# The instruction lists of a decoder layer's four engines in a new order

**Profile.** One profiled execution on the slowest core, in us unless ns is written; L12 is line 12 of the kernel. 1 busy time (PEld: TensorE's weight loads), 2 busy tenths in 40 slices (PEclk: granted clock), 3 DMA queues, 4 the chain that ended last, 5 costly groups with the idle time before them and its releaser, 6 DMA issues.

```text
span 146.7 us, 1394 instructions; the slowest of 8 cores (141.5 to 146.7 us)
## 1 busy us (share of the span) xinstructions
PE 101.8 (69%) x438; PEld 66.8 (45%) x438; DVE 113.6 (77%) x202; ACT 52.9 (36%) x126; POOL 67.7 (46%) x72
## 2 busy tenths in 40 slices
PE   5897699999999990979579979995700291020581
PEld 5684376888657660768367424443100040020350
DVE  0506699929598999964799898899799959999921
ACT  3141404434749886296030110037400330182230
POOL 6551016313977738050466560600697054186820
PEclk9998857858888886557857888886555557555555
DMA  4999999990000000000000000000000000000002
GB/s 111 236 300 290 332 366 335 328 335 18 2 0 7 0 0 0 0 0 0 0 0 0 0 0 4 0 0 0 0 0 0 2 0 0 0 0 0 0 0 71
DMA packets 2023, 10.05 MB, mean 68 GB/s; under 512 B 224, under 2 KB 480, under 8 KB 1120
## 3 DMA queue, kind: packets, MB, share of 16 engines
q1 hardware_dynamic: 2016, 9.96, 21.6%
HBM read 9.70 MB, written 0.26 MB: 68 GB/s over the span
## 4 chain that ended last, share of the span: by engine, by line
DVE 45%; PE 37%; DMA 9%; issue 3%; POOL 1%; SPq 1%; ACT 1%; DVEq 0%
PE bank L582 13%; DMA ffn_raw<-up_w 9%; PE bank L684 7%; DVE xn L874 5%; DVE res L1029 5%; PE bank L605 3%; PE bank L704 3%; PE bank L628 3%; PE bank L743 2%; DVE kq L976 2%; DVE wv_raw L975 2%; PE bank L766 2%; DVE kq L959 2%; DVE row_min L884 2%; DVE T L881 2%
## 5 line engine op out<-in xcount | busy, mean ns | idle before, releaser
L582 PE MATMUL bank<-xnT,wkq_raw 128*128 128x256 f32 x64 | 20.0, 474 | 1.7 <-DMA wkq_raw<-wkq 1.0
L346 POOL TENSOR_TENSOR ffn_raw<-ffn_raw,w_s 128x1024 bf16<-128x1024 bf16 x6 | 11.6, 1927 | 13.3 <-DVE ffn_raw L959 13.3
L704 PE MATMUL bank<-ctx_sb,xn2T 128*128 128x512 f32 x32 | 17.2, 699 | 0.0
L582 PEld LDWEIGHTS bank<-xnT,wkq_raw 128*128 128x128 f32 x64 | 14.7, 239 | 4.8 <-DMA wkq_raw<-wkq 1.4
L336 POOL TENSOR_TENSOR w_y<-w_y,w_m 128x1024 f32<-128x1024 f32 x6 | 13.7, 2287 | 6.2 <-DVE w_m L956 6.2
L322 POOL TENSOR_TENSOR kq_prod<-kq 128x256 f32<-128x256 f32 x8 | 6.5, 807 | 20.1 <-ACT kq L503 20.1
L293 POOL TENSOR_TENSOR ln_rstd<-ln_var,minus_half 128x1 f32<-128x1 f32 x6 | 3.4, 574 | 23.0 <-DVE ln_var L870 21.8
L339 POOL TENSOR_TENSOR ffn_raw<-w_y,w_m 128x1024 bf16<-128x1024 f32 x6 | 12.8, 2132 | 0.5
L898 DVE TENSOR_REDUCE w_s<-ffn_raw 128x128 f32<-128x2048 f32 x3 | 6.8, 2282 | 6.8 <-DMA ffn_raw<-gate_w 4.3
L719 PE MATMUL bank<-ident_b,ffn_raw 128*128 128x128 bf16 x48 | 5.4, 281 | 9.2 <-ACT kq L466 8.7
L704 PEld LDWEIGHTS bank<-ctx_sb,xn2T 128*128 128x128 f32 x32 | 7.0, 222 | 8.6 <-issue 8.2
(11 more groups left out here) (152 smaller groups left out, 230.4 us busy)
## 6 DMA issues: line engine op xcount, KB each, us to landing
wkq_raw<-wkq SPq DMA_DIRECT2D x4, 512.0 KB, 12.2
ctx_sb<-ctx_t SPq DMA_DIRECT2D x2, 1024.0 KB, 26.0
ffn_raw<-gate_w SPq DMA_DIRECT2D x1, 1024.0 KB, 9.0
ffn_raw<-up_w SPq DMA_DIRECT2D x1, 1024.0 KB, 13.3
ffn_raw<-down_w SPq DMA_DIRECT2D x1, 1024.0 KB, 16.9
wv_raw<-wv_down SPq DMA_DIRECT2D x1, 1024.0 KB, 19.4
wo_sb<-wv_up SPq DMA_DIRECT2D x1, 1024.0 KB, 23.4
x_all<-x SPq DMA_DIRECT2D x1, 258.0 KB, 3.0
```

What stands on the lines that cost most here:

```text
L346: nc.gpsimd.tensor_tensor(blocks_of(q), blocks_of(q), spread(w_s[:, n, S8, nb]), ALU.mult).then_inc(w_done, 1)
L582: m = nc.tensor.matmul(dst, w[:, c], xnT[:, c], start=(c == 0), stop=(c == EC - 1))
L704: m = nc.tensor.matmul(y_ps[q], xn2T[:, h, c], ctx_sb[:, 2 * q:2 * q + 2, c], start=(c == 0), stop=(c == EC - 1))
```

**Timings so far.**

| | before |
|---|---|
| time, median of 3 runs | 148.08 us (146.62 to 148.25) |
| the profiled execution | 148.53 us, its span 146.7 us |
| cores in it | 141.5 to 146.7 us |
| TensorE matmul busy | 101.8 us (69%) |
| VectorE busy | 113.6 us (77%) |
| ScalarE busy | 52.9 us (36%) |
| GpSimd busy | 67.7 us (46%) |
| chain that ended last | VectorE 45%, TensorE 37%, DMA 9%, issue 3% |

**Computes.**

```python
# attention, 16 heads of 64; only the DIAGONAL of the softmax is used
scores = triu(K @ Q.T / 8), zeros set to the lowest float
attn = softmax(scores)
v = diag(attn) * (inputs @ WV_down)            # per head
x = x + inputs + mean_over_heads(v @ WV_up)     # inputs = layernorm(x)
# a layer chosen for each token, of 8
x = x + layernorm(x)[s] @ ctx[layer_idx[s]].T
# feed-forward, x and the weights rounded to 4-bit values, a scale for each block of 16
h = silu(q(x) @ q(gate_w).T) * (q(x) @ q(up_w).T)
x = x + q(h) @ q(down_w).T
```

**Change tried.** No instruction is added, taken away or altered. The calls at the end of each engine's function stand in a new order. On GpSimd and VectorE the rounding of the weights (`weight_round`, `weight_floor`, `weight_clip`, `weight_scales`) is placed differently among the softmax, the attention and the norms; on TensorE the first maxima stand ahead of the first scores, all value projections ahead of the attention's transpose, and two cross products of half 0 ahead of half 1's attention; in the tail the calls of the two halves of the hidden layer alternate otherwise.

```diff
@@ -375,40 +375,39 @@
             nc.gpsimd.tensor_copy(ident_b[:], ident[:]).then_inc(const_done, 1)
             rstd(0, 0)
             rstd(0, 1)
+            product(0)
             find_layers()
-            product(0)
             product(1)
+            attention_residual()
             product(2)
             product(3)
-            attention_residual()
+            weight_round(0)
             product(4)
             product(5)
+            weight_round(1)
             product(6)
-            weight_round(0)
+            weight_scale(0)
             product(7)
-            weight_scale(0)
-            weight_round(1)
             weight_round(2)
             weight_scale(1)
             rstd(1, 0)
             weight_scale(2)
+            weight_quotients(4)
             weight_round(3)
-            weight_quotients(4)
+            weight_round(4)
             rstd(1, 1)
             weight_quotients(5)
             rstd(2, 0)
             weight_scale(3)
+            weight_scale(4)
             rstd(2, 1)
-            weight_round(4)
             weight_round(5)
-            weight_scale(4)
             weight_scale(5)
             hidden_round(0)
             hidden_scale(1, 0)
             hidden_scale(0, 0)
             hidden_round(1)
             hidden_scale(0, 1)
-
         @block.scalar
         def _(act):
             def copy_tokens():
@@ -501,72 +500,71 @@
             def project(k):
                 act.wait_ge(qk_full, k + 1)
                 nc.scalar.mul(kq[:, k], qk_ps[k % 2], QK_SCALE).then_inc(kq_ready, 1)
-
             copy_tokens()
             project(0)
-            copy_head_rows()
             project(1)
             copy_scores0(0)
+            project(2)
             copy_scores0(1)
-            project(2)
             project(3)
+            project(4)
+            weight_magic(0)
             exp0(0)
             copy_scores0(2)
             copy_scores0(3)
-            project(4)
             project(5)
-            weight_magic(0)
             project(6)
+            weight_magic(1)
+            project(7)
             exp0(1)
-            project(7)
+            copy_scores0(4)
             exp0(2)
+            copy_scores0(5)
             exp0(3)
-            copy_scores0(4)
-            copy_scores0(5)
-            weight_magic(1)
             copy_scores0(6)
-            copy_value(0)
             copy_scores0(7)
             exp0(4)
-            weight_magic(2)
+            exp0(5)
             copy_scores1(0)
             copy_scores1(1)
-            exp0(5)
+            copy_value(0)
+            exp0(6)
+            exp0(7)
+            copy_head_rows()
             copy_value(1)
-            exp0(6)
-            diagonal_exp(0)
-            exp0(7)
             exp1(0)
             copy_scores1(2)
             copy_scores1(3)
+            copy_value(2)
+            diagonal_exp(0)
+            weight_magic(2)
+            copy_value(3)
+            copy_attnT(0)
             exp1(1)
-            copy_attnT(0)
-            copy_value(2)
-            copy_value(3)
+            weight_magic(3)
             exp1(2)
             exp1(3)
+            copy_weights(0)
             diagonal_exp(1)
-            weight_magic(3)
-            copy_weights(0)
+            copy_xn2T(0)
             copy_attnT(1)
-            copy_xn2T(0)
-            copy_weights(1)
             weight_magic(4)
             copy_xn2T(1)
+            weight_magic(5)
+            copy_weights(1)
             x_magic(0)
-            weight_magic(5)
             copy_weights(2)
             copy_xqT(0)
+            x_magic(1)
+            copy_weights(3)
             silu(0, 0)
-            copy_weights(3)
-            x_magic(1)
+            copy_xqT(1)
             silu(0, 1)
-            copy_xqT(1)
+            copy_weights(4)
             silu(1, 0)
             silu(1, 1)
             hidden_magic(0, 0)
             hidden_magic(1, 0)
-            copy_weights(4)
             hidden_magic(1, 1)
             copy_weights(5)
             hidden_magic(0, 1)
@@ -574,7 +572,6 @@
             copy_hqT(1, 0)
             copy_hqT(1, 1)
             copy_hqT(0, 1)
-
         @block.tensor
         def _(pe):
             def weigh(dst, w):
@@ -781,69 +778,68 @@
             project(0)
             project(1)
             project(2)
+            diagonal(0)
+            spread_maxima(0)
+            diagonal(1)
+            spread_maxima(1)
             scores0(0)
-            spread_maxima(0)
-            spread_maxima(1)
             project(3)
             project(4)
+            project(5)
             scores0(1)
-            diagonal(0)
-            diagonal(1)
+            project(6)
             diagonal(2)
+            project(7)
+            scores0(2)
             diagonal(3)
-            project(5)
+            scores0(3)
+            spread_maxima(2)
+            value(0)
             diagonal(4)
-            project(6)
+            scores1(0)
             diagonal(5)
-            project(7)
-            diagonal(6)
-            scores0(2)
-            value(0)
-            scores0(3)
-            diagonal(7)
-            scores1(0)
-            spread_maxima(2)
             value(1)
             scores1(1)
+            diagonal(6)
+            diagonal(7)
             value(2)
+            value(3)
             transpose_attention(0)
-            value(3)
             spread_attention(0)
+            project_values(0)
             transpose_weights(0, (attnT_ready[0], 1))
-            project_values(0)
+            transpose_xn2(0)
+            cross(0, 0)
+            cross(0, 1)
             transpose_attention(1, (wt_copied, 1))
             spread_attention(1)
+            cross(0, 2)
+            project_values(1)
+            cross(0, 3)
+            transpose_xn2(1)
             transpose_weights(1, (attnT_ready[1], 1))
-            transpose_xn2(0)
-            project_values(1)
-            cross(0, 0)
-            cross(0, 1)
-            cross(0, 2)
-            transpose_xn2(1)
-            cross(0, 3)
             cross(1, 0)
             cross(1, 1)
             cross(1, 2)
             cross(1, 3)
             transpose_weights(2, (wt_copied, 2))
             transpose_x(0, (wt_copied, 3))
+            gate_up(0, 0)
             transpose_weights(3, (xqT_ready[0], 1))
-            gate_up(0, 0)
+            transpose_x(1, (wt_copied, 4))
             gate_up(0, 1)
-            transpose_x(1, (wt_copied, 4))
+            transpose_weights(4, (xqT_ready[1], 1))
             gate_up(1, 0)
             gate_up(1, 1)
-            transpose_weights(4, (xqT_ready[1], 1))
             transpose_weights(5, (wt_copied, 5))
             transpose_hidden(0, 0, (wt_copied, 6))
             transpose_hidden(1, 0)
+            transpose_hidden(1, 1)
             down(0, 0)
-            transpose_hidden(1, 1)
             down(1, 0)
             transpose_hidden(0, 1)
             down(1, 1)
             down(0, 1)
-
         @block.vector
         def _(dve):
             steps = [0]
@@ -1094,87 +1090,86 @@
             for h in range(HALVES):
                 normalise(0, h, x_in[:, h], xn[:, h])
             weight_amax(0)
-            input_scales()
             weight_amax(1)
-            softmax0(0)
             weight_max(0, 2)
             weight_scales(0, 2)
             weight_quotients(0)
+            softmax0(0)
             weight_quotients(1)
             weight_floor(0)
+            weight_amax(2)
             softmax0(1)
-            weight_amax(2)
+            weight_floor(1)
             weight_clip(0)
+            weight_quotients(2)
             softmax0(2)
+            softmax0(3)
+            weight_max(2, 1)
+            softmax1(0)
+            weight_scales(2, 1)
             copy_diagonal()
-            weight_floor(1)
-            weight_quotients(2)
-            softmax0(3)
+            input_scales()
             shift_diagonal(0)
-            softmax1(0)
-            weight_max(2, 1)
-            weight_floor(2)
+            weight_clip(1)
+            scale_down_reciprocals()
             attention_weights(0)
             weight_quotients(3)
+            weight_floor(2)
+            scale_values(0, 0)
+            scale_values(0, 1)
             softmax1(1)
-            weight_clip(1)
-            scale_values(0, 0)
+            add_attention(0)
+            shift_diagonal(1)
+            normalise(1, 0, res[:, 0], xn2[:, 0])
             weight_clip(2)
-            scale_values(0, 1)
-            shift_diagonal(1)
             attention_weights(1)
-            add_attention(0)
+            weight_floor(3)
+            weight_floor(4)
             scale_values(1, 0)
-            normalise(1, 0, res[:, 0], xn2[:, 0])
+            select_layers(0, 0)
             scale_values(1, 1)
-            weight_floor(3)
-            weight_scales(2, 1)
-            scale_down_reciprocals()
-            select_layers(0, 0)
+            select_layers(0, 1)
```

(27 more changed lines are left out.)

**Forecast.** No single engine was taken to bound the kernel, but a relay of VectorE, TensorE and short hand-offs. Terms 5.0 + 1.5 + 1.5 - 0.8 = 7.2 us, shaved to 6, gave 142.0 us, range 138.0 to 146.0.

**After the run.** Run time went down by 6.4%.

The kernel takes 138.63 us (median, 137.8 to 139.82) where the one before takes 148.07 us in the same comparison. The ratio is 0.936, with a 95% interval of 0.919 to 0.953: faster, by 9.4 us. The profiled executions show 137.8 us after (span 136.0 us) and 148.53 us before (span 146.7 us). All kernels here were timed in three comparisons, in which the kernel before took 148.07, 148.32 and 148.42 us, so that their medians can be set beside each other to some tenths of a us. Each time is the median of all runs, and in some of these one die's cores had a lower granted clock than the other's: in one of the four runs of the kernel after, and in three of four with the value projection put back.

The account below looks back on a forecast made before the run.

Parts of the forecast that it names:

- the first mechanism: Before the second half's gate and up products, VectorE's tiny block-scale operations wait for GpSimd's rounding pass; about 5.0 us leave.
- two terms of the sum: The sum's gains were 5.0 us for the second half's block scales, 1.5 for hidden scales, 1.5 for the attention hand-off.
- The collision's size: Second half's block scales: VectorE operations of 1.59, 2.04 and 1.98 us wait for GpSimd; about 5.0 us leave the relay.
- The hidden scales: On VectorE, the hidden scales have the same hit, 1.85 us, of which some 1.5 us should go.
- The attention hand-off: Last value projection moved ahead of the attention transpose: output projection about 3.5 us earlier, only 1.5 us counted at the end.
- drawing half 0's cross products ahead: On TensorE, half 0's cross products now split half 1's attention, one reason the hand-off counts only 1.5 us at the end.
- strongest counter-case: GpSimd passes hit VectorE's small operations elsewhere, four or five times 1.8 us; ends at 150 us; slower by over 1%: 0.06.
- the moved value projection: TensorE's last value projection, 3.73 us, now runs in TensorE's idle time, bringing the output projection about 3.5 us forward.
- the tail: In the hidden layer's tail, half 1's clip waits for more VectorE work, a cost of 0.8 us.
- elsewhere: Collisions appearing at unnamed places, for which the 7.2 us sum was shaved to 6.
- the maxima: First scores wait for the maximum of the second weight: 1.2 us of TensorE idle, hidden by later waits.

**Why the kernel became faster, and where the forecast was right and wrong.**

The forecast was 142.0 us, 138.0 to 146.0; the kernel takes 138.63 us where it took 148.07. The direction and the first mechanism were right. The time lies only 0.6 us above the low end, because the gain, forecast as 6 us, was 9.4 us, and two terms of the sum were too small. That it stayed inside the range is in part luck: costs that the sum did not have, or had too small, took back some of what these terms missed.

**The main cause** is that GpSimd no longer rounds late weight pieces while VectorE makes the second half's norm and block scales. With only this moved in the kernel before, the time fell from 148.32 to 141.48 us, 6.8 us. With this put back into the kernel after, together with a like hit of 1.86 us on the hidden scales, it rose from 138.63 to 145.95 us, 7.3 us. In the profile, operations on 128x16 elements that took 1.59, 2.04 and 1.98 us take 0.23, 0.17 and 0.17 us, and in the run with the collision restored each long operation ends within 0.15 us of the end of a 2.1 us GpSimd pass.

The Trainium skill, "SBUF — State Buffer", section "Who interferes with whom", says why: VectorE and GpSimd have one pair of ports in common, which one instruction holds to its end while the other engine waits in full. By that section a reduction on trn2 never takes the pair, while `tensor_scalar` in its fast modes and operations with two SBUF inputs can. The trace agrees: the reduction between the hits took 0.42 us under a running pass, and the `TENSOR_SCALAR` next to it 1.59 us.

**The collision's size, forecast 5.0 us, was too small.** The sum took the three scale operations and left out the norm right before them, which had the same hit: 2.20 us before, 0.41 us after. VectorE's timeline of the kernel before has it in this row.

```profile
104.46 2.20 DVE L874 TENSOR_SCALAR xn<-res,ln_mv,ln_rstd 128x256 f32<-128x256 f32 x1 [0.66 <-POOL ln_rstd L293]
```

The norm gives back 1.79 us and the three scale operations 1.36, 1.87 and 1.81 us, 6.8 us in all, as the run with this alone measured.

**The hidden scales, forecast 1.5 us, were right in size.** Their stretch fell from 4.05 to 2.42 us, 1.6 us. It stayed at 4.05 us in the run that moved only the rounding, and was 4.05 us again in the run with the collision restored, whose clips let a GpSimd pass fall on them.

**The attention hand-off, forecast 1.5 us at the end, was the largest miss.** The last norm's statistics start 5.3 us earlier (102.97 to 97.69); in the run that moved only the rounding they start at 102.26. Part of these 5.3 us is the main cause in another place, which the forecast did not name. In the kernel before, GpSimd's passes of an earlier weight piece also held two operations that make the attention weights of half 0 (the first 128 tokens), and another, from 72.20 to 74.13, held the norm behind half 0's attention. VectorE's timeline of the kernel before, GpSimd's of the same kernel, and VectorE's of the kernel after:

```profile
54.03 2.04 DVE L1004 TENSOR_TENSOR dg_t<-dg_t 128x16 f32<-128x16 f32 x1
56.31 1.98 DVE L1008 TENSOR_TENSOR dg_t<-dg_t,attn 128x16 f32<-128x16 f32 x1
72.27 2.00 DVE L874 TENSOR_SCALAR xn<-res,ln_mv,ln_rstd 128x256 f32<-128x256 f32 x1
```

```profile
53.91 2.13 POOL L336 TENSOR_TENSOR w_y<-w_y,w_m 128x1024 f32<-128x1024 f32 x1 [3.50 <-DVE w_m L956]
56.12 2.14 POOL L339 TENSOR_TENSOR ffn_raw<-w_y,w_m 128x1024 bf16<-128x1024 f32 x1
```

```profile
55.37 0.17 DVE L1000 TENSOR_TENSOR dg_t<-dg_t 128x16 f32<-128x16 f32 x1 [1.66 <-ACT dg_t L452]
65.23 0.41 DVE L870 TENSOR_SCALAR xn<-res,ln_mv,ln_rstd 128x256 f32<-128x256 f32 x1 [0.38 <-POOL ln_rstd L293]
```

All three long operations lie on the chain that ended last in the kernel before, and TensorE stood idle 3.90 us until the weights came. In the kernel after the same three take 0.17, 0.17 and 0.41 us, 5.3 us less, of which a wait of 1.66 us for ScalarE takes part back. No run undid this alone, so its share is read from the traces and not measured.

Two steps of the forecast failed here. One was the claim that drawing half 0's cross products ahead costs half 1 what it gains. In the new order they fill the time in which TensorE would wait for half 1's attention, and VectorE selects layers meanwhile. With the crosses together again the kernel took 143.76 us, 5.1 us more, and TensorE stood 4.6 us before that attention. The forecast's strongest counter-case, four or five new hits of GpSimd's passes on small operations, came true twice, on half 1's attention weights (1.92 and 1.57 us); they cost TensorE nothing in the kernel after, as the crosses run meanwhile. The other failed step was pricing the moved value projection by order alone: with it put back, the kernel took 143.59 us, 5.0 us more, of which its own time is 2.4 us. In the four slower cores this was followed by an output projection of 5.65 to 6.65 us, not 4.46 us, and in one of them by a granted clock of 0.54, near the lower level of 1.2 GHz, where the kernel after has 0.81. Filling the idle gap of 1.9 us with seven products whose result is never read brought the time down to 141.78 us, but the projection was back at 4.46 us in only three of the six cores that are not at full clock. The Trainium skill, "TensorE: Matmul & The Clock Gate", section "What's actually happening", puts it so: "the default state is throttled, and activity releases the throttle." The runs agree in part: three of the filled cores had 0.81 in that stretch, and three had 0.66 to 0.71 with the gap filled. What else lowers the clock there stays open.

These two costs do not add up. The last norm's statistics start 5.3 us earlier with everything moved, and each of the two, undone alone, costs 5.0 or 5.1 us. One reason can be seen: in the kernel before, TensorE transposed half 1's attention weights at 70.09 us without a wait, so there was no gap for the crosses to fill; the gap comes with half 0's earlier hand-off. At the end, everything but the rounding is worth 2.9 us (141.48 to 138.63), the hidden scales and the costs below included. Seen from the other side it is 2.4 us (148.32 to 145.95), which is not clear of noise (ratio 0.976 to 1.003).

**The costs: the tail, forecast 0.8 us, was 1.2 us in the profile**, and with its old order alone the kernel took 136.91 us, 1.7 us less. VectorE waits 0.69 us for a magic number, and a scaling takes 1.59 us and not 0.69 us under a GpSimd pass; such hits were forecast as "elsewhere", without a place. Another cost had no term: with the collision gone in both, the stretch from the last norm to the hidden scales took 14.67 us after and 13.51 us in the run with the late rounding alone. In the kernel after VectorE waits 0.96 us there for ScalarE's first silu, which stands behind a copy of weight piece 3 (0.99 us); in the other run that copy was done before. The transpose of weight piece 4 between the gate products is the lesser part, as a wait of 1.30 us stayed where the run with the collision restored moved it out. No run changed this alone. The first scores start 3.75 us later (18.36 and not 14.61), after a TensorE wait of 2.23 us for the maxima that the forecast put at 1.2 us. As forecast this is hidden: the transpose of half 0's attention weights starts at 56.45 and not at 58.76.

**What to carry to other kernels.**

A VectorE operation far above the time of its like, which ends with a GpSimd pass, is a wait and not work. Count every operation in the stretch that has this hit, the norm as well as the scales, and look for the same hit in every other stretch on the chain. Place GpSimd's long passes beside reductions and operations that read PSUM: in the kernel after, the reduction over the hidden products took 1.22 us and a product with one input in PSUM 0.69 us under such passes, as without them. When TensorE waits for a hand-off, move independent products of the kernel into the gap, where they cost no time. Do not count on a filled gap for the clock: compare all cores, as half of them may show nothing. When a change is a new order of several lists, undo parts both ways, since a part undone alone can cost more than it adds to the kernel before.

**What was not expected of the hardware.**

Behind the same gap on TensorE, 1.90 to 2.55 us long, four cores of one execution took 3.69 us for the 16 products of the output projection and the other four 5.65 to 6.65 us, where all eight cores of the kernel after took 4.46 us. A pass of 2.1 us on GpSimd held an operation on 128x16 elements for 2.04 us, twelve times its 0.17 us, and three more around it.
